# Experts' coefficients spread by DMA, and the last head's outputs added by VectorE

### Which function is being tuned?

```python
h = _layernorm(x) * (1 + ca) + sa
q, k, v = rope(h @ w_aq), rope(h @ w_ak), h @ w_av        # 8 heads of 128
p = softmax(q k^T / 128, causal)
x = x + ga * einsum('bihd,hdm->bim', p v, w_ao)
h = _layernorm(x) * (1 + cb) + sb
shared = (silu(h @ shared_gate) * (h @ shared_up)) @ shared_down
probs = softmax(h @ router)                               # 8 experts
coef = sum over the top 2 of one_hot(index) * prob        # tokens x 8
routed = sum_e coef[:, e] * ((silu(h @ gate[e]) * (h @ up[e])) @ down[e])
x = x + gb * (routed + shared)
```

### Which lines change?

Four things. (1) `coef` is transposed once for each block (step c: four transposes of a 128x8 tile into 8 partitions), copied to SBUF by VectorE, and each of its rows is spread over 64 partitions by a DMA; VectorE multiplies with that from SBUF. GpSimd's spreads and the sixteen C units in the PSUM ring go. (2) The gate of the attention is applied by ScalarE as it takes a head's outputs; for the last head VectorE takes, gates and adds them in one operation from PSUM, and the step G goes. (3) The experts' tiles lie in other buffers (`attnT`, `tables`, `probsT[0]`). (4) The down product of a group comes three groups behind its gate and up, and the end of the last heads is written out for each engine.

```diff
-LAST = """
-T' 4 1; I' 6; N' 6; I' 7; E 0; T' 5 0; N' 7; J 0 0; J 0 1; A' 0 0; T' 5 1; T' 6 0; T' 6 1; A' 0 1; T' 7 0; A' 0 2; A' 0 3
-T' 7 1; O' 0; J 0 2; U 0; J 0 3; A' 1 0; A' 1 1; A' 1 2; A' 1 3; A' 1 4; A' 1 5; A' 1 6; A' 1 7; J 0 4; G 1 0
-s 1; s 2; s 3; s 4; O' 1; G 1 1; F 1 0; U 1; H 0; F 1 1; M 3 0; M 3 1; C 1; Z 3; r 3
-"""
-BETWEEN = {3: "Y 3 0; Y 3 1", 4: "L 3 0; L 3 1", 5: "J 1 0; E 1; J 1 1; J 1 2", 9: "J 1 3; J 1 4"}
+LAST = {
+    "PE": """
+T' 4 1; E 0; T' 5 0; T' 5 1; A' 0 0; A' 0 1; U 0; T' 6 0; T' 6 1; A' 0 2; A' 0 3; T' 7 0; T' 7 1; U 1
+A' 1 0; A' 1 1; A' 1 2; A' 1 3; c 0; c 1; F 1 0; A' 1 4; A' 1 5; A' 1 6; A' 1 7; U 2; F 1 1; U 3; D 0; D 1
+""",
+    "DVE": """
+I' 6; T' 4 1; I' 7; E 0; T' 5 0; T' 5 1; J 0 1; J 0 2; T' 6 0; T' 6 1; O' 0; U 0; T' 7 0; T' 7 1; J 0 3; J 0 4
+c 0; c 1; U 1; H 0; F 1 0; M 3 0; O' 1; U 2; C 1; F 1 1; M 3 1; H 1; Z 3; C 2; U 3; H 2; C 3
+""",
...
+BETWEEN = {3: "Y 3 0; Y 3 1", 5: "L 3 0; L 3 1", 6: "E 1; J 1 0; J 1 1; J 1 2", 7: "J 1 3; J 1 4", 9: "c 2", 12: "c 3"}
...
-        if 0 <= i - 2 < GROUPS:
-            out.append(f"D {i - 2}")
+        if 0 <= i - 3 < GROUPS:
+            out.append(f"D {i - 3}")
...
+            def spread_coef(j):
+                wait_ring(sp, ring_done, ("c", j))
...
+                for g in range(EPAIRS):
+                    for e in (0, 1):
+                        row = coefT(j)[2 * g + e:2 * g + e + 1, :]
+                        sp.dma_start(coef_buf(j, g)[P // 2 * e:P // 2 * (e + 1), :],
+                                     bass.AP(row.tensor, row.offset, [[row.ap[0][0], 1], [0, P // 2], [1, BLOCK]]),
+                                     ).then_inc(coef_loaded[coef_slot(j, g)], 16)
...
-                act.copy(to, ps[:, OUT_BANK, :]).then_inc(outT_taken, 1)
+                act.activation(to, ps[:, OUT_BANK, :], ACT.Copy,
+                               scale=mod_all[:, GATE, n // H:n // H + 1]).then_inc(outT_taken, 1)
...
-            def gate_attention(b, k):
...
+            def take_last(n, k):
+                part = attnT[:, n // H, cols_of(k)]
...
+                dve.scalar_tensor_tensor(part, ps[:, OUT_BANK, :], mod_all[:, GATE, n // H:n // H + 1], part,
+                                         ALU.mult, ALU.add).then_inc(outT_taken, 1)
...
-                dve.tensor_tensor(act_buf(i), gated_buf(i), bank_of(unit), ALU.mult).then_inc(ring_done, 1)
+                dve.tensor_tensor(act_buf(i), gated_buf(i), coef_buf(j, place - 1), ALU.mult).then_inc(coef_applied, 1)
...
-                elif kind == "C":
-                    c = coef_index(of[0])
-                    pe.wait_ge(coef_spread, c + 1)
-                    ins = turn(bank, [coef_buf(c)[:, t, :] for t in range(TPB)])
+                elif kind == "c":
+                    b, k = divmod(of[0], NBLK)
+                    pe.wait_ge(route_steps, ROUTE * (b + 1))
+                    for i, t in enumerate(tiles_range(k)):
+                        ins = pe.transpose(bank[0:E, P * i:P * (i + 1)], coef[:, b, t, :], ident[:])
```

### What did one profiled run look like?

How to read it: one execution, slowest core, us unless ns; L and a number is a source line. 1 busy time by engine, 2 the same in 40 slices (tenths; PEclk the granted TensorE clock), 3 DMA queues, 4 the chain that set the end, 5 groups by cost and what they waited for, 6 DMA issues and landing times.

```text
span 470.5 us, 7674 instructions
## 1 busy us (share of the span) xinstructions
PE 433.6 (92%) x2608; PEld 366.6 (78%) x2608; DVE 382.6 (81%) x840; ACT 300.6 (64%) x655; POOL 306.1 (65%) x314
## 2 busy tenths in 40 slices
PE   2659899999989999999999999999998999899995
PEld 2548788898869888788888888888886878677883
DVE  5877888898998886888788878898899567698874
ACT  3544767586757677767676767767585685356542
POOL 3315776889878796789886778888887634430310
PEclk9967999999999999999999999999998999999999
DMA  8612121212211211122212112121211300000001
GB/s 285 184 23 68 46 47 45 49 44 66 47 44 46 47 45 46 40 52 47 62 37 59 46 46 47 45 46 45 46 46 46 107 0 1 0 2 20 5 23 45
DMA packets 16390, 24.03 MB, mean 51 GB/s; under 512 B 2528, under 2 KB 7136, under 8 KB 16352
## 3 DMA queue, kind: packets, MB, share of 16 engines
q1 hardware_dynamic: 15456, 21.96, 18.7%
q0 software_dynamic: 320, 1.05, 0.6%
q10 hardware_dynamic: 576, 0.53, 0.5%
HBM read 5.71 MB, written 1.05 MB: 14 GB/s over the span
## 4 chain that ended last, share of the span: by engine, by line
PE 72%; DVE 14%; POOL 4%; ACT 4%; DMA 3%; issue 1%; SPq 0%; DVEq 0%; ACTq 0%
PE ps L992 57%; PE ps L1004 14%; DVE normed L782 2%; DMA swapped<-sin_part 2%; PE ps L1074 2%; POOL probs L532 1%; DVE neg_max L815 1%; POOL turned L521 1%; ACT probs L631 1%; DVE probs L910 1%; DVE turned L805 1%; ACT hT L611 1%; DVE probs L917 1%; DVE sin_part L798 1%; DVE stats L760 1%
## 5 line engine op out<-in xcount | busy, mean ns | idle before, releaser
L532 POOL TENSOR_SCALAR probs<-probs,inv_sum 128x128 f32<-128x128 f32 (+7 forms) x128 | 95.7, 749 | 75.2 <-DVE inv_sum L820 74.6
L631 ACT ACTIVATE probs<-ps,neg_max 128x128 f32<-128x128 f32 (+7 forms) x128 | 95.5, 746 | 56.0 <-DVE neg_max L815 55.8
L644 ACT CAST probsT_hi<-ps 128x512 fp32r<-128x512 f32 (+1 forms) x192 | 90.3, 480 | 45.0 <-PE ps L1004 43.4
L815 DVE TENSOR_REDUCE neg_max<-ps 128x1 f32<-128x128 f32 (+7 forms) x128 | 95.7, 747 | 21.5 <-PE ps L1074 21.1
L834 DVE TENSOR_TENSOR probsT_lo<-ps,probsT_hi 128x512 fp32r<-128x512 f32 (+1 forms) x192 | 102.5, 547 | 11.9 <-ACT probsT_hi L644 11.5
L1004 PE MATMUL ps<-ident,probs 128*128 128x128 f32 x592 | 95.5, 275 | 4.2 <-POOL probs L532 2.2
L521 POOL TENSOR_TENSOR turned<-turned,swapped 128x512 f32<-128x512 f32 x60 | 77.5, 1291 | 9.6 <-DMA swapped<-sin_part 9.5
L992 PE MATMUL ps<-k_hi,q_hi 128*128 128x128 f32 (+2 forms) x192 | 75.4, 393 | 8.6 <-DVE k_lo L809 4.9
L1004 PEld LDWEIGHTS ps<-ident,probs 128*128 128x128 f32 x592 | 70.6, 141 | 15.7 <-DVE probsT_lo L834 3.0
L992 PE MATMUL ps<-k_hi,q_lo 128*128 128x128 f32 (+2 forms) x192 | 66.8, 348 | 0.0
L992 PE MATMUL ps<-k_lo,q_hi 128*128 128x128 f32 (+2 forms) x192 | 66.5, 346 | 0.0
(11 more groups left out here) (148 smaller groups left out, 909.5 us busy)
## 6 DMA issues: line engine op xcount, KB each, us to landing
swapped<-sin_part SPq DMA_DIRECT2D x124, 128.0 KB, 2.3
out_dram<-rows SPq DMA_DIRECT2D x4, 256.0 KB, 2.3
probs<-in_w_qk SPq DMA_DIRECT2D x1, 896.0 KB, 12.0
tables<-in_w_gate_up SPq DMA_DIRECT2D x1, 640.0 KB, 3.7
rows<-in_x SPq DMA_DIRECT2D x2, 256.0 KB, 3.5
tables<-in_cos_t SPq DMA_DIRECT2D x1, 512.0 KB, 6.7
tables<-in_sin_t SPq DMA_DIRECT2D x1, 512.0 KB, 7.6
probs<-in_w_vT POOLq DMA_DIRECT2D x1, 512.0 KB, 9.2
```

The source lines that it names most:

```text
L532: pool.tensor_scalar(probs[:, t % 4, 0:w], probs[:, t % 4, 0:w], inv_sum[:, t:t + 1], 1.0, ALU.mult, ALU.mult).then_inc(probs_ready, 1)
L631: act.activation(probs[:, t % 4, 0:w], score_pair(t)[:, at:at + w], ACT.Exp, bias=neg_max[:, t:t + 1], accum_out=row_sum[:, t:t + 1]).then ...
L644: act.copy(probsT[t // TPB][0][:, j0:j0 + k, P * (t % TPB):P * (t % TPB + 1)], bank_of(unit)[:, 0:k * P].rearrange("p (j i) -> p j i", i=P ...
L815: dve.tensor_reduce(neg_max[:, t:t + 1], score_pair(t)[:, at:at + (t + 1) * P], AX.X, ALU.max, negate=True).then_inc(max_ready, 1)
```

### How fast was the old version?

| | us |
|---|---|
| median of 3 runs | 472.37 |
| the profiled execution's own time | 472.37 |
| its span | 470.5 |
| TensorE (PE) busy | 433.6 (92%) |
| VectorE (DVE) busy | 382.6 (81%) |
| ScalarE (ACT) busy | 300.6 (64%) |
| GpSimd (POOL) busy | 306.1 (65%) |
| chain that ended last | PE 72%, DVE 14%, POOL 4%, ACT 4%, DMA 3% |

### What was expected?

TensorE was taken to set the pace where the change acts. From 472.4 us, 5.2 for transposes and 1 for GpSimd's work came off and 0.5 for stalls was added, written as 465.7, put at 466 us, range 463 to 471.

### What happened to the run time?

New time over old: 1.187, so slower.

The kernel takes 560.12 us (median of 4 runs, 559.5 to 562.26) against 472.38 us before: 1.187 times as long (95% interval 1.183 to 1.192), or 88 us more. The range of the prediction, 463 to 471 us, is missed on the far side.

A forecast was written before the change was run, and what follows sets the result against it.

The forecast's parts named there:

- the spreads cost nothing: Experts' phase: the 32 transfers spreading coefficients got no term in the sum, appearing only as a risk.
- The way to the other side: Blocks 1 to 3: one-partition spreads too slow, 2 us more per routed pair, about 478 us; slower had chance 0.10.
- The removed transposes: Experts' phase, TensorE: sixteen coefficient transposes go, 7.0 us, less 1.8 us for four new steps, leaving 5.2 us.
- charged for stalls: Routed groups: 0.5 us added because VectorE's work per group is only just below TensorE's.
- The margin called thin: Routed group: VectorE's three operations, near 0.69 us each, sum to 2.06 us against TensorE's 2.10 us.
- The last head's additions: From 404.96 us: GpSimd's spreads and last addition leave the chain, VectorE adds from PSUM; about 1 us gained.
- ScalarE's takes: Head stages: 30 remaining takes rise from 589 to at most 690 ns, charged nothing as ScalarE ends no waits there.

### Why was the prediction wrong?

**The main cause.** In the changed kernel each row of coefficients lies in one SBUF partition, and a transfer reads that partition 64 times to fill 64 others. Reads from one partition pass at about 27 GB/s (128 KB in 4.77 us, the median of eight issues), and a block of 512 tokens needs eight such transfers. In the trace the sixteen transfers of the first two blocks take from 405.76 us to the last landing at 475.84 us: 70.1 / 16 = 4.4 us each in the mean, 35 us for a block. A block of five groups is 5 x 2.10 = 10.5 us of TensorE's work. VectorE waited 91.4 us for coefficients, and the kernel became 88 us slower (472.38 to 560.12 us). With nothing changed but the source, so that the 64 reads of each transfer went to 64 partitions, the kernel took 468.39 us and the wait was 1.0 us. With half the bytes from the one partition a transfer took 2.32 us and the kernel 487.8 us; with 16 source partitions a transfer took 1.30 us and the kernel 472.93 us.

The Trainium skill bears on this: its page "SBUF — State Buffer", section "Door 1: The DMA port swizzle", says that DMA bandwidth depends on how many of 16 ports the partitions reach, that four neighbouring partitions share one, and gives 27.6 GB/s for partitions 0 to 3 and 104 GB/s for 0 to 15, both for transfers of 1 MiB. By the first figure a transfer of 128 KB from one row would take an estimated 4.7 us. The runs here agree: 131,072 / 4.77 us = 27 GB/s from one partition and 101 GB/s from sixteen.

**The step that failed: the spreads cost nothing.** The sum had no term for the 32 transfers that spread the coefficients, and no reason was given for putting them at nothing. The kernel's transfers of the rotary halves make that look safe: they have the same size and the same queue and land in 2.3 us. But they read 64 partitions and the spreads read one, and what was put at nothing cost 88 us.

**The way to the other side was named, and mis-sized.** The prediction had it that the spreads, read from one partition each, might go through slower than the groups need, with a cost of 2 us per pair of groups, 12 us in all and 478 us, inside a chance of 0.10 for slower. The mechanism is the one that happened. Its size is 88 us: a pair of experts needs two transfers, 2 x 4.4 = 8.8 us, where its group has 2.1 us of TensorE's work, so VectorE waited before each of the 16 routed groups, 5.7 us in the mean, and no later group caught up. The 32 transfers make 32 x 4.4 = 140 us. From 405.76 us to VectorE's last multiplication by coefficients the changed kernel took 142.3 us; in the kernel before that multiplication starts 56.8 us behind the same time. That is 85.6 us of the loss. Another 1.7 us lie behind the last transfer, where TensorE's granted clock was 0.50: the last six products took 2.94 us against 1.75, the last four transposes 1.10 us against 0.64.

**The removed transposes were worth less than 5.2 us.** All sixteen coefficient transposes were charged at 0.44 us each, 7.0 us, less 1.8 us for the new ones. The price of one is right: with the old path back they are on the chain at 0.44 us. Their number is not. In the kernel before, the chain that ended last holds nine of them, all behind 431 us, 9 x 0.44 = 4.0 us. Six more stand in 410 to 430 us, where the chain goes mostly over VectorE, and the last one runs beside VectorE's last products. Less the same 1.8 us for the new ones that is 2.2 us. Measured is about 1 us: the kernel with fast spreads took 468.39 us, the one with the old coefficient path and all else changed 469.47 us, and the ranges of the two overlap, so even that is uncertain. By the two medians some 4 of the 5.2 us did not come (5.2 - 1.1), where 0.5 us was charged for stalls.

**The margin called thin was none.** VectorE's three operations of a routed group were summed to 2.06 us and set against TensorE's 2.10. With fast spreads the chain goes over them, 0.70 + 0.69 + 0.61 us and the small gaps between, and the next routed group starts 2.15 us later (450.57, 452.72, 454.87 us). In 440 to 450 us VectorE was then busy 9.09 us (8.57 in the kernel before), TensorE 9.38 (10.0 before). Two more things held this kernel back: VectorE waited 1.0 us for one landing, and at the end TensorE had been waiting for VectorE (busy 3.44 of the 5 us up to 460 us), its clock in 460 to 465 us was 0.52 against 1.00 before, and the last six products took 2.44 us against 1.75. How the missing 4 us divide among these was not separated.

**The last head's additions and the order.** About 1 us was taken for them. With the old coefficient path and everything else changed the kernel took 0.9959 of before (0.9928 to 0.999), so some 2 us less, between 0.5 and 3.4. That term was right in sign and roughly in size; which of its parts (additions from PSUM, new order, down products three groups behind) brought it was not separated.

**The sum as written.** 472.4 - 5.2 - 1 + 0.5 is 466.7, not the 465.7 that the prediction gives and puts at 466. Beside 88 us the slip decides nothing. That the kernel with fast spreads, 468.39 us, lies in the range of 463 to 471 us doesn't bear the sum out either, since its largest term did not come.

**ScalarE's takes.** They were to rise from 589 to at most 690 ns at no cost. They take 692 ns (median of 26), 2 ns above that bound, and the head stages end no later than before (the last head's last row maximum at 389.3 us, 390.7 us before). The step that they cost nothing held.

### What carries over to other kernels?

Price a DMA inside SBUF by the partitions that it reads as well as those it writes: a broadcast of one row to 64 partitions took 4.77 us where the same bytes from 64 partitions went at one transfer per 0.60 us. When work is taken off the busiest engine, add up the next engine's work per step, waits and copies included; here the two were 2% apart (2.06 and 2.10 us), and the gain ended there. Count only those pieces that are on the chain that ended last, nine of sixteen in this case. A likeness (same size, same queue) is a price only if the pattern at both ends is the same too. And a risk that is named wants its own estimate of time per transfer, set against the work that it has to keep up with: here 35 us of transfers against 10.5 us of work per block.

### What did the runs show of the hardware?

- Reads from one SBUF partition by DMA, with 64 partitions written: 4.77 us for 128 KB and 2.32 us for 64 KB, 27 to 28 GB/s; from 16 neighbouring partitions 1.30 us (101 GB/s); from 64 no more than 0.60 us, where it may be the issue and not the transfer that sets the spacing.
- The DMA engines' busy share does not tell what is moved: 0.84 at 36 GB/s in the changed kernel, 0.65 at 151 GB/s with 64 source partitions, both in 440 to 450 us.
- Behind slow transfers the issues themselves become slow: in the changed kernel they took 0.52, 0.60 and 1.96 us, then mostly 4.7 to 4.8 us; with half the bytes the median of eight was 2.32 us, with 64 source partitions 0.60 us. A queue that has room for only a few transfers would do this; its depth was not measured.
- TensorE, left idle by the waits, also got a lower clock: 0.50 of full speed in 440 to 450 us, its lower level of 1.2 GHz, against 1.00 before. Its first down matmul of a group rose from a mean of 473 to 679 ns. As long as the transfers set the pace this is a consequence and not a cause; only behind the last transfer did it lengthen the kernel, by the 1.7 us above. With fast spreads the mean was 447 ns.
